# Four graph layers in one launch: the passage from the attention pass to the second gather pass rewritten

## The chip, the cores and the metric

The kernel runs on one core of a Trainium2 chip. Its engines are TensorE (PE in the profile), VectorE (DVE), ScalarE (ACT), GpSimd (POOL) and SyncE (SP). The metric is the device time of one launch in microseconds.

## The reference

A graph has 6250 nodes with 128 features and 100000 edges, sorted by destination. Four layers follow one another, each as `x = x + layer(relu(layernorm(x)))`. The first two, between which the change lies, are:

```python
def _L0_gnn_ref(feature, Wq, Wk, Wv, Wscale, src, dst):
...
    scores = jnp.einsum('ehd,ehd->eh', q[src], k[dst]) * D ** (-0.5)
    mx = jax.ops.segment_max(scores, dst, num_segments=N)
    ex = jnp.exp(scores - mx[dst])
    den = jax.ops.segment_sum(ex, dst, num_segments=N)
    a = ex / den[dst]
    msg = v[src] * a[:, :, None]
    ft = jax.ops.segment_sum(msg, dst, num_segments=N)
    rst = (ft.reshape(N, H * D) @ Wscale.T).reshape(N, H, IN)
    return rst.sum(axis=1) + feature
def _L1_gnn_ref(x, edge_index, edge_attrs, W1_w, W1_b):
...
    deg_inv = jnp.where(deg > 0, 1.0 / jnp.sqrt(deg), 0.0)
    norm = deg_inv[from_] * deg_inv[to_]
    x_i = x[from_]
    x_j = x[to_]
    m_j = norm[:, None] * (x_j + x_j * x_i @ W1_w.T + W1_b)
    out = jax.ops.segment_sum(m_j, to_, num_segments=n)
    out = jnp.where(out >= 0, out, NEG_SLOPE * out)
```

The third layer multiplies by one of eight relation matrices and a sigmoid gate for each edge and sums over the edges, the fourth does so without the gate.

## The kernel before

All is float32. Nodes lie in 49 tiles of 128 (`NODE_TILES`). Edges lie in 784 tiles of 128 (`EDGE_TILES`), one tile to a step; 48 more steps (`EXTRA`) serve edge tiles that cross into another node tile. There are four gather passes, one for each layer. In each, GpSimd issues indirect DMAs that fetch one row for each edge of a tile, TensorE multiplies them by a one-hot matrix of destinations, and VectorE adds the product to `SUMS` at the tile's window.

**The first pass (attention)** goes in quads of four steps: 832 gathers (`L951`), 208 quads (`QUADS`), 26 chunks of 8 quads (`SCAN`). The softmax needs the maximum over all edges of a node, so a chunk's weights are found when its eight quads have their scores, and the values are used ten quads later (`LAG`). VectorE's loop, step `s`, for quad `i = s`, `b = s - 10` and `a = s - 11`:

- `times(i)` (`L583`) multiplies gathered queries by expanded keys, `make_hotT` (`L577`) makes the matrix that expands the next keys, `total(i)` (`L591`) reduces to scores.
- `weigh(b)` (`L637`) multiplies gathered values by the weights into `vw`; four `add0` (`L656`) add quad `a`'s products from PSUM, each behind the one before it.
- Once a chunk: `row_max` (`L608`, `L609`), `turns` (`L619` to `L622`), `below_max` (`L627` to `L631`), then `lower` (`L665`), which multiplies the open window's sums by `factor`.
- Every fourth quad `near_windows` (`L648`) loads 16 registers.

ScalarE makes the one-hot images of the value product (`make_hot`, four `L1073` and one `L1076`), copies the weights' four columns beside the values (`columns`, `L1082`), moves the row maxima (`enter` `L1092`, `split` `L1099`), takes the exponential (`L1105`), copies the turned weights from PSUM to the SBUF tile `weight` (`L1109`) and makes the factor (`L1117`). TensorE expands keys (`expand`, `L1347`) and makes the value products (`value`, `L1388`, four matmuls, shown as eight), each into a PSUM bank of its own. The images for `value` are double-buffered in `onehot`. The loops are written out step by step; each engine's order is the order of the code, and semaphores join the engines.

**Between the passes.** GpSimd divides `SUMS` by the softmax sums (`p0_in`, `L963`, 13 batches of four tiles), TensorE turns them (`L1425`) and multiplies by `wsT` (`L1432`), ScalarE copies the turned batches (`turned_copy`, `L1161`), VectorE adds the product to `X` (`node_add`, `L753`) and takes statistics (`L761`). When all 49 tiles have theirs, VectorE finishes the layer norm (`norm_stats` `L386` to `L391`, ScalarE's root `L1009`, `norm_scale` `L396`, `L397`), then `dinv`, the inverse root of the degree (`L770`, `L771`), and its copy into the last column of the table `Tst` (`L780`). `H` = relu of the normalised `X` is made by ScalarE for 26 tiles (`L1167`) and by VectorE for 23 (`L778`, `L783`); VectorE multiplies four parts of it by `dinv` into `Tst` (`L787`), and SyncE stores each part to `t1_d` in HBM (`L1599`). SyncE loads the relation weights `w2` and `w3` before these stores (`L1593`, `L1594`). GpSimd zeroes `SUMS` (`L958`) and begins the gathers from `t1_d` (`L932`) when all parts have landed.

**The second pass** sums the table's rows: GpSimd's gathers into a ring of eight slots, TensorE's product (`L1451`), VectorE's one-hot images (`L510`) and additions (`L710`), ScalarE's copy of the rows that the extra steps need (`keep`, `L1147`). The 48 images of the extra steps are made ahead of it. The third and fourth passes go alike, from larger tables.

## Time and profile before

| what | us |
|---|---|
| median of 3 runs (4560.33 to 4561.41) | 4560.45 |
| profiled execution | 4562.74 |
| its span | 4560.9 |
| GpSimd busy | 3154.6 (69%) |
| TensorE busy | 2942.3 (65%) |
| VectorE busy | 2403.2 (53%) |
| ScalarE busy | 1440.7 (32%) |

The profile is of one execution. Its page lists for every group of instructions how long they were busy, the mean of one and the idle time of their engine just before them with what ended it. The timeline gives instructions in order of time. The chain of work that ended last is followed back from the end. TensorE's granted clock is at one of two levels, 1.2 and 2.4 GHz; over the span it is 0.588 of the upper one.

### The profile page before, as it was taken

The numbers are of one execution on the slowest core, as the hardware profiler recorded it, in microseconds if no ns is written. First come the engines' busy times: TensorE is split into PE (matmuls) and PEld (weight loads), VectorE is DVE, ScalarE is ACT, GpSimd is POOL, SyncE is SP. The second block draws the span as 40 slices with busy tenths as digits, with TensorE's granted clock in tenths as the row PEclk, the third lists the DMA queues.
The fourth block names the chain that finished last, engine by engine and source line by source line (L and its number), as shares of the span: only waits on it lengthen the run. The fifth ranks groups of instructions, "written<-read, shape, count | busy, mean of one in ns | idle before, by whom it ended". The sixth has DMA issues, their size and how long they took to land.

```text
span 4560.9 us, 68317 instructions
## 1 busy us (share of the span) xinstructions
PE 2942.3 (65%) x9820; PEld 2060.2 (45%) x9820; DVE 2403.2 (53%) x7709; ACT 1440.7 (32%) x4393; POOL 3154.6 (69%) x3319
## 2 busy tenths in 40 slices
PE   5676667666546666666677666666668666666665
PEld 4566566556524444433444443444434344444444
DVE  4677777777644444444475444444446444444444
ACT  3344444444412222222274222222223222222221
POOL 4777777777357777777634777777772677777775
PEclk8667776777655555555586555555559555555555
DMA  5555555555132222222233121211124212122122
GB/s 163 155 158 156 156 158 156 157 154 156 42 68 53 53 53 53 53 53 53 44 125 132 53 53 52 53 53 52 53 52 182 88 53 52 52 53 52 52 53 67
DMA packets 197650, 396.55 MB, mean 87 GB/s; under 512 B 59750, under 2 KB 91774, under 8 KB 197502
## 3 DMA queue, kind: packets, MB, share of 16 engines
q0 software_dynamic: 115568, 264.75, 22.6%
q1 hardware_dynamic: 80462, 129.51, 8.8%
q8 instruction: 44, 0.72, 0.1%
q14 instruction: 104, 0.85, 0.1%
q10 hardware_dynamic: 1472, 0.72, 0.1%
HBM read 327.24 MB, written 67.50 MB: 87 GB/s over the span
## 4 chain that ended last, share of the span: by engine, by line
PE 30%; DMA 28%; issue 16%; POOL 13%; DVE 9%; DVEq 3%; ACT 1%; ACTq 0%; POOLq 0%; SPq 0%
DMA ring<-t_d,row_of 25%; PE ps L1451 18%; POOL ring L932 8%; POOL arena L951 5%; DVE SUMS L710 3%; PE ps L1347 3%; DMA arena<-qv_d,src_of 2%; PE ps L1388 2%; PE ps L1478 2%; PE ps L1479 2%; DVE SUMS L656 1%; DVEq L648 1%; PE ps L1416 1%; DVEq L710 1%; PE ps L1277 1%
## 5 line engine op out<-in xcount | busy, mean ns | idle before, releaser
L932 POOL DMA_INDIRECT ring<-t_d,row_of x2352 | 2219.9, 944 | 866.6 <-issue 394.6
L1451 PE MATMUL ps<-ring,onehot 128*128 128x128 f32 (+1 forms) x4704 | 1855.0, 498 | 1142.8 <-DVE SUMS L710 579.8
L1451 PEld LDWEIGHTS ps<-ring,onehot 128*128 128x128 f32 x4704 | 1178.6, 311 | 1820.2 <-DVE SUMS L710 968.0
L1147 ACT ACTIVATE arena<-ring 128x128 f32 (+1 forms) x2352 | 730.3, 311 | 2249.3 <-DMA ring<-t_d,row_of 2249.3
L710 DVE TENSOR_TENSOR SUMS<-SUMS,ps 128x128 f32 (+1 forms) x2352 | 679.7, 289 | 1332.0 <-PE ps L1451 1326.6
L951 POOL DMA_INDIRECT arena<-qv_d,src_of x832 | 812.2, 976 | 264.6 <-issue 221.5
L510 DVE TENSOR_SCALAR onehot<-iota_row,col 128x128 f32<-128x128 f32 x2352 | 753.7, 321 | 346.3 <-PE ps L1451 344.0
L1347 PE MATMUL ps<-big,ring 128*128 x1664 | 352.5, 378 | 252.7 <-DVE ring L577 251.6
L1347 PEld LDWEIGHTS ps<-big,ring 128*128 128x128 f32 x1664 | 304.2, 274 | 288.8 <-issue 288.1
L1388 PE MATMUL ps<-vw,onehot 128*128 128x133 f32 x1664 | 357.8, 381 | 62.8 <-DVE SUMS L656 58.2
L1073 ACT ACTIVATE onehot<-iota_row,rel_of 128x128 f32<-128x128 f32 x832 | 264.5, 389 | 359.4 <-PE ps L1388 359.4
L1388 PEld LDWEIGHTS ps<-vw,onehot 128*128 128x128 f32 x1664 | 318.4, 280 | 94.9 <-issue 77.5
L583 DVE TENSOR_TENSOR ring<-arena,ps 128x512 f32<-128x512 f32 x208 | 142.7, 686 | 219.4 <-issue 156.5
L656 DVE TENSOR_TENSOR SUMS<-SUMS,ps 128x133 f32 x832 | 236.8, 285 | 28.1 <-PE ps L1388 22.4
L1076 ACT ACTIVATE onehot<-onehot,ones 128x512 f32<-128x512 f32 x208 | 150.1, 722 | 6.7
L591 DVE TENSOR_REDUCE score<-ring 128x16 f32<-128x512 f32 x208 | 141.6, 681 | 1.8
L637 DVE TENSOR_TENSOR vw<-arena,weight 128x512 f32<-128x512 f32 x208 | 142.0, 683 | 0.0
L577 DVE TENSOR_SCALAR ring<-shared,iota_col 128x512 f32<-128x512 f32 x208 | 104.4, 502 | 6.4 <-DMA shared<-rel_d 5.8
L1478 PE MATMUL ps<-shared,hT 128*128 128x512 f32 x196 | 106.0, 623 | 0.0
L1479 PE MATMUL ps<-shared,hT 128*128 128x512 f32 x196 | 101.2, 598 | 0.0
L888 POOL TENSOR_TENSOR X<-X,hs 128x128 f32 (+1 forms) x49 | 22.1, 453 | 66.1 <-ACT hs L1017 66.1
L1201 ACT ACTIVATE arena<-ps,gate 128x128 f32<-128x128 f32 x196 | 56.0, 369 | 26.7 <-DVE gate L819 18.5
(207 smaller groups left out, 1471.9 us busy)
## 6 DMA issues: line engine op xcount, KB each, us to landing
shared<-rel_d SPq DMA_DIRECT2D x208, 256.0 KB, 3.5
t_d<-arena SPq DMA_DIRECT2D x98, 512.0 KB, 2.6
ring<-t_d,row_of POOLq DMA_INDIRECT x2352, 2.5
arena<-qv_d,src_of POOLq DMA_INDIRECT x832
qv_d<-arena SPq DMA_DIRECT2D x24, 256.0 KB, 2.1
t_d<-arena SPq DMA_DIRECT2D x3, 838.5 KB, 13.9
own<-own_d SPq DMA_DIRECT2D x104, 16.2 KB
out<-X SPq DMA_DIRECT2D x1, 1600.0 KB
```

What stands on the lines that cost most here:

```text
L510: return v.tensor_scalar(where, iota_row[:], col[:, 0, bass.ds(step, 1)], col[:, 1, bass.ds(step, 1)] if weighted else None, ALU.is_equal, ...
L656: v.tensor_tensor(to, to, ps[2 + t % QUAD][:, 0:ACCW].rearrange("p (a f) -> p a f", a=1), ALU.add).then_inc(a0["added"], 1)
L710: v.tensor_tensor(to[:, at, 0:width], to[:, at, 0:width], ps[k % RING][:, 0:width].rearrange("p (a f) -> p a f", a=1), ALU.add).then_inc(g ...
L932: g.indirect_dma_start(ring[:, k, 0:width], None, table, bass.IndirectOffsetOnAxis(ap=row_of[:, kind, s:s + 1], axis=0)).then_inc(q["rows" ...
L951: g.indirect_dma_start(held[:, t % (HOLD * QUAD), :], None, qv_d[:, :], bass.IndirectOffsetOnAxis(ap=src_of[:, t:t + 1], axis=0)).then_inc ...
L1073: a.activation(hot0[:, k, j, :], iota_row[:], ACT.Abs, scale=-1.0, bias=rel_of[:, i * QUAD + j:i * QUAD + j + 1]).then_inc(a0["distance"], 1)
L1147: a.activation(where[:, bass.ds(at, 1), 0:width], ring[:, k, 0:width].rearrange("p (a f) -> p a f", a=1), ACT.Copy).then_inc(done, 1)
L1347: ins = t.matmul(ps[i % 2][:, j * F:(j + 1) * F], hotT[:, i % 2, j * P:(j + 1) * P], K[:, bass.ds(at_win[i * QUAD + j], 1), :].rearrange(" ...
L1388: t.matmul(ps[2 + j][:, 0:ACCW], hot0[:, i % 2, j, :], vw[:, i % 2, j, :], start=True, stop=True).then_inc(a0["summed"], 1)
L1451: t.matmul(ps[k][:, 0:width], onehot[:, k, :], ring[:, k, 0:width], start=True, stop=True).then_inc(g["summed"], 1)
L1478: t.matmul(ps[b][:], hT[:, k, :], w[:, 0:half, :].rearrange("p q f -> p (q f)"), start=True, stop=True)
L1479: t.matmul(ps[b + 1][:], hT[:, k, :], w[:, half:RELS, :].rearrange("p q f -> p (q f)"), start=True, stop=True).then_inc(d["prod"], 1)
```

## The change

Four things are rewritten. (1) The softmax weights stay in PSUM: `turn_weights` puts chunk `c`'s into bank 4 or 5, and `weigh` and `columns` read them there; the SBUF tile `weight` and ScalarE's copy go. Since both engines read one bank, `columns(i)` waits for `weigh(i)` and `weigh(i)` for `columns(i - 1)`; ScalarE's `columns(b)` therefore stands behind `make_hot(b + 1)`. Value products are written two to a bank, and an addition waits for its pair. (2) The loops end at step 206; the rest of the first pass is written out, with the images of the last eight quads in six places (`tail_hot`). (3) The layer norm behind the first pass goes in three groups of tiles (`LN_PARTS`: 20, 16, 13). The table's rows come straight from `X` as relu(X * rstd * dinv + shift * dinv): ScalarE makes the first 36 tiles' between its batch copies, VectorE the last 13. `dinv` and its copy stand ahead of the batches, `H` is made by ScalarE beside the second pass, the memset of `SUMS` goes from GpSimd to VectorE, and the 48 extra images go into the pass's first 56 tiles (`FIRST`). (4) The stores of the table stand ahead of the loads of `w2` and `w3` on SyncE; the gather passes share their row semaphores.

```diff
-PARTS = [(a, min(a + 13, NODE_TILES)) for a in range(0, NODE_TILES, 13)]
-H_PARTS = 2
+LN_PARTS = [(0, 20), (20, 36), (36, NODE_TILES)]
+FIRST = 7 * RING
...
+        tail_hot = [hot0[:, 0], *plain, hot0[:, 1], hot0[:, 0], plain[0]]
...
+        weight = [ps[4 + k][:, 0:P].rearrange("p (h g) -> p g h", h=HEADS) for k in range(2)]
...
                 v.wait_ge(sm["weights"], c + 1)
                 at_least(v, a0["summed"], QUAD * (i - 1))
+                at_least(v, a0["wcol"], i)
...
-                v.wait_ge(a0["summed"], t + 1)
+                v.wait_ge(a0["summed"], t // 2 * 2 + 2)
...
-            for s in range(QUADS + LAG + 1):
+            for s in range(QUADS - 1):
...
+            for b in range(LASTQ - 3, LASTQ):
+                weigh(b)
+                add_quad(b - 1)
+            times(QUADS - 1)
+            total(QUADS - 1)
+            add_quad(LASTQ - 1)
+            row_max(LASTC)
+            turns(LASTC)
+            below_max(LASTC)
+            near_windows(LASTQ)
+            lower(LASTC)
+            weigh(LASTQ)
+            for b in range(LASTQ, QUADS):
+                if b + 1 < QUADS:
+                    weigh(b + 1)
...
-            tile_batches(v, [(1, node_add(p0, None)), (0, batch_stats(p0))])
-            v.wait_ge(p0["stats"], NODE_TILES)
-            norm_stats(1)
-            norm_scale(1)
             v.wait_ge(act_step, 4)
             link(v.reciprocal(dtmp[:, 1, :], dtmp[:, 0, :]))
             link(v.scalar_tensor_tensor(dinv[:], deg, 0.0, dtmp[:, 1, :], ALU.is_gt, ALU.mult), "dinv")
+            link(v.tensor_copy(Tst[:, :, F], dinv[:]), "t1_dinv")
...
+            for b in range(BATCHES + 1):
+                if b < BATCHES:
+                    node_add(p0, None)(b, b % 2, b // 2, size(b))
+                if due:
+                    t1_scale(*due)
+                    due = None
+                if b:
+                    batch_stats(p0)(b - 1, (b - 1) % 2, (b - 1) // 2, size(b - 1))
+                    done = min(b * TILES, NODE_TILES)
+                    for n, (first, last) in zip("abc", LN_PARTS):
+                        if done == last:
+                            v.wait_ge(p0["stats"], last)
+                            norm_stats("1" + n, first, last)
+                            due = ("1" + n, first, last)
...
+            v.wait_ge(p0["inn"], BATCHES)
+            v.memset(SUMS[:], 0.0).then_inc(s_zeroed, 1)
...
+                if 0 <= b < QUADS:
+                    a.wait_ge(sm["weights"], b // SCAN + 1)
+                    columns(b)
+                if step == 0 and 0 <= c < SCANS:
+                    split(c)
...
+            for b in range(BATCHES + 2):
+                if b < BATCHES:
+                    turned_copy(p0)(b, b % 2, b // 2, min(TILES, NODE_TILES - b * TILES))
+                for n, (first, last) in zip("abc", LN_PARTS):
+                    if b == -(-last // TILES) + 1:
+                        root("1" + n, first, last)
+                        if n != "c":
+                            work = itertools.chain(work, t1_rows("1" + n, first, last))
+                for _ in range(2 + (b > 7)):
+                    next(work, None)
...
-                    at_least(t, a0["added"], i * QUAD + j - QUAD + 1)
-                    t.matmul(ps[2 + j][:, 0:ACCW], hot0[:, i % 2, j, :], vw[:, i % 2, j, :], start=True, stop=True).then_inc(a0["summed"], 1)
+                    if j % 2 == 0:
+                        at_least(t, a0["added"], i * QUAD + j - QUAD + 2)
+                    t.matmul(ps[2 + j // 2][:, j % 2 * ACCW:(j % 2 + 1) * ACCW], hot_of(i)[:, j, :], vw[:, i % 2, j, :], start=True, stop=True).then_inc(a0["summed"], 1)
```

VectorE around the last query-key product of the first pass. Before, a register load, the product (`L583`) and the score come in the midst of additions and a weighing (`L637`) of earlier quads:

```order
L648 TENSOR_LOAD win0
L650 ISA x2
L583 TENSOR_TENSOR ring<-arena,ps1 128x512
L656 ISA
L656 TENSOR_TENSOR SUMS<-SUMS,ps2 128x133
L656 ISA
L656 TENSOR_TENSOR SUMS<-SUMS,ps3 128x133
L591 TENSOR_REDUCE score<-ring 128x4x4
L656 ISA
L656 TENSOR_TENSOR SUMS<-SUMS,ps4 128x133
L637 TENSOR_TENSOR vw<-arena,weight 128x4x128
L656 ISA
```

In the changed kernel the quads before are finished; the product is `L604`, the score `L612`, an addition `L679`, and the row maximum `L629` follows:

```order
L679 TENSOR_TENSOR SUMS<-SUMS,ps3 128x133
L604 TENSOR_TENSOR ring<-arena,ps1 128x512
L612 TENSOR_REDUCE score<-ring 128x4x4
L679 ISA
L679 TENSOR_TENSOR SUMS<-SUMS,ps2 128x133
L679 ISA
L679 TENSOR_TENSOR SUMS<-SUMS,ps2 128x133
L679 ISA
L679 TENSOR_TENSOR SUMS<-SUMS,ps3 128x133
L679 ISA
L679 TENSOR_TENSOR SUMS<-SUMS,ps3 128x133
L629 SCALAR_TENSOR_TENSOR run<-pen,ps6 128x128
```

The weighings of quads 197 to 199 have moved ahead of the last product, and the additions of 199 stand between the score and the maximum.

ScalarE between the row maxima and the factor of the last chunk. Before, images (`L1073`, `L1076`), columns (`L1082`) and the copy of the weights (`L1109`) alternate:

```order
L1073 ACTIVATE onehot<-iota_row,rel_of 128x128 x4
L1076 ACTIVATE onehot<-onehot,ones 128x512
L1092 ACTIVATE turn_v<-ps7 1x4x64
L1092 ACTIVATE turn_p<-ps7 1x4x64
L1099 ACTIVATE turn_f<-turn_m 1x128x2
L1082 ACTIVATE vw<-weight 128x4x4
L1073 ACTIVATE onehot<-iota_row,rel_of 128x128 x4
L1076 ACTIVATE onehot<-onehot,ones 128x512
L1105 ACTIVATE run<-below 128x128
L1109 ACTIVATE weight<-ps7 128x4x32
L1082 ACTIVATE vw<-weight 128x4x4
L1117 ACTIVATE factor<-ps6 128x4
```

In the changed kernel (images `L1160` and `L1164`, now in `ring` too, maxima `L1181` and `L1188`, exponential `L1194`, factor `L1201`, columns `L1171`):

```order
L1160 ACTIVATE onehot<-iota_row,rel_of 128x128 x4
L1164 ACTIVATE onehot<-onehot,ones 128x512
L1181 ACTIVATE turn_v<-ps7 1x4x64
L1181 ACTIVATE turn_p<-ps7 1x4x64
L1160 ACTIVATE ring<-iota_row,rel_of 128x128 x4
L1164 ACTIVATE ring<-ring,ones 128x512
L1188 ACTIVATE turn_f<-turn_m 1x128x2
L1160 ACTIVATE ring<-iota_row,rel_of 128x128 x4
L1164 ACTIVATE ring<-ring,ones 128x512
L1194 ACTIVATE run<-below 128x128
L1201 ACTIVATE factor<-ps6 128x4
L1171 ACTIVATE vw<-ps5 128x4x4
```

The columns of quads 197 to 199 have moved ahead, the copy of the weights is gone, and images of the last chunk stand between the moves of the maxima.

VectorE at the end of the batches between the passes. Before, the statistics of all 49 tiles, the root's use, `dinv` and its copy come after the last batch:

```order
L761 BN_STATS stats<-X 128x6
L386 TENSOR_TENSOR ln<-stats 128x49
L387 TENSOR_TENSOR ln<-stats 128x49
L388 TENSOR_TENSOR ln<-stats 128x49
L389 TENSOR_TENSOR ln<-ln 128x49
L390 TENSOR_SCALAR ln<-ln 128x49
L391 SCALAR_TENSOR_TENSOR ln<-ln 128x49
L396 RECIPROCAL rstd<-ln 128x49
L397 SCALAR_TENSOR_TENSOR shift<-ln,rstd 128x49
L770 RECIPROCAL dtmp<-dtmp 128x49
L771 SCALAR_TENSOR_TENSOR dinv<-SUMS,dtmp 128x49
L780 COPY arena<-dinv 128x49
```

In the changed kernel the first group's 20 tiles get theirs between the fifth and the seventh batch (`L803` adds a batch, `L824` and `L825` multiply by `dinv`):

```order
L811 BN_STATS stats<-X 128x6 x4
L407 TENSOR_TENSOR ln<-stats 128x20
L408 TENSOR_TENSOR ln<-stats 128x20
L409 TENSOR_TENSOR ln<-stats 128x20
L410 TENSOR_TENSOR ln<-ln 128x20
L411 TENSOR_SCALAR ln<-ln 128x20
L412 SCALAR_TENSOR_TENSOR ln<-ln 128x20
L803 TENSOR_TENSOR X<-X,ps4 128x512
L417 RECIPROCAL rstd<-ln 128x20
L418 SCALAR_TENSOR_TENSOR shift<-ln,rstd 128x20
L824 TENSOR_TENSOR scale1<-rstd,dinv 128x20
L825 TENSOR_TENSOR scale1<-shift,dinv 128x20
```

The layer norm's small operations now stand between the batches, and nothing of `dinv` is left among them.

## Rows read from the trace of the kernel before

**Rows 1.** Costliest groups: busy us, mean ns, idle before them.

```profile
L932 POOL DMA_INDIRECT ring<-t_d,row_of x2352 | 2219.9, 944 | 866.6 <-issue 394.6
...
L1388 PE MATMUL ps<-vw,onehot 128*128 128x133 f32 x1664 | 357.8, 381 | 62.8 <-DVE SUMS L656 58.2
...
L951 POOL DMA_INDIRECT arena<-qv_d,src_of x832 | 812.2, 976 | 264.6 <-issue 221.5
```

**Rows 2.** GpSimd's timeline: start, us, engine, line, operation, idle before.

```profile
1163.72 1.21 POOL L951 DMA_INDIRECT arena<-qv_d,src_of  x1 [0.30 <-issue]
1217.20 2.05 POOL L963 TENSOR_TENSOR onehot<-SUMS,rden 128x512 f32<-128x512 f32 x2 [52.27 <-DVE dtmp L746]
...
1233.51 1.55 POOL L963 TENSOR_TENSOR onehot<-SUMS,rden 128x512 f32 x2 [0.30 <-PE ps L1425]
1244.76 5.53 POOL L958 MEMSET SUMS<- 128x6517 f32 x1 [9.70 <-DVE dinv L771]
1280.92 0.99 POOL L932 DMA_INDIRECT ring<-t_d,row_of  x1 [30.62 <-DMA t_d<-arena]
```

**Rows 3.** VectorE's timeline, end of the first pass, same columns.

```profile
1170.62 0.69 DVE L583 TENSOR_TENSOR ring<-arena,ps 128x512 f32<-128x512 f32 x1 [4.99 <-DMA arena<-qv_d,src_of]
...
1175.37 0.41 DVE L608 TENSOR_TENSOR_SCAN run<-pen,ps 128x128 f32<-128x128 f32 x1
...
1182.93 0.29 DVE L631 TENSOR_TENSOR below<-ps,top 128x128 f32<-128x128 f32 x1
...
1186.82 0.68 DVE L637 TENSOR_TENSOR vw<-arena,weight 128x512 f32<-128x512 f32 x1
...
1214.13 0.30 DVE L656 TENSOR_TENSOR SUMS<-SUMS,ps 128x133 f32 x1 [0.21 <-DVE SUMS L656]
1214.64 0.29 DVE L656 TENSOR_TENSOR SUMS<-SUMS,ps 128x133 f32 x1 [0.21 <-DVE SUMS L656]
```

**Rows 4.** VectorE's timeline, layer norm and table rows.

```profile
1216.78 0.25 DVE L746 SCALAR_TENSOR_TENSOR dtmp<-SUMS 128x49 f32<-128x49 f32 x1
1222.38 0.69 DVE L753 TENSOR_TENSOR X<-X,ps 128x512 f32<-128x512 f32 x1 [5.36 <-PE ps L1432]
...
1241.32 0.25 DVE L386 TENSOR_TENSOR ln<-stats 128x49 f32<-128x49 f32 x1
...
1244.73 5.62 DVE L780 COPY arena<-dinv 128x49 f32<-128x49 f32 x1
1250.39 5.98 DVE L778 TENSOR_SCALAR arena<-X,rstd,shift 128x128 f32<-128x128 f32 x23
1256.41 1.69 DVE L783 TENSOR_SCALAR arena<-arena 128x2944 f32<-128x2944 f32 x1
1258.13 6.90 DVE L787 TENSOR_TENSOR arena<-arena,dinv 128x1664 f32<-128x1664 f32 x4
```

**Rows 5.** Chain that ended last: start, us, what.

```profile
1163.72 6.82 DMA arena<-qv_d,src_of
...
1265.06 15.60 DMA t_d<-arena
```

**Rows 6.** TensorE's timeline: value products of one quad each.

```profile
1160.35 1.15 PE L1388 MATMUL ps<-vw,onehot 128*128 128x133 f32 x8 [0.55 <-DVE SUMS L656]
...
1209.10 2.11 PE L1388 MATMUL ps<-vw,onehot 128*128 128x133 f32 x8 [0.97 <-DVE SUMS L656]
```

**Rows 7.** ScalarE's timeline: image, columns, rows of H.

```profile
1195.25 1.28 ACT L1073 ACTIVATE onehot<-iota_row,rel_of 128x128 f32<-128x128 f32 x4 [3.20 <-PE ps L1388]
...
1197.19 0.20 ACT L1082 ACTIVATE vw<-weight 128x16 f32<-128x16 f32 x1
...
1243.96 10.11 ACT L1167 ACTIVATE arena<-X,shift,rstd 128x128 f32<-128x128 f32 x26 [0.85 <-DVE shift L397]
```

**Rows 8.** VectorE's timeline: first, fourth, eighth step of one chunk.

```profile
1089.66 0.69 DVE L583 TENSOR_TENSOR ring<-arena,ps 128x512 f32<-128x512 f32 x1 [1.12 <-issue]
...
1107.97 0.69 DVE L583 TENSOR_TENSOR ring<-arena,ps 128x512 f32<-128x512 f32 x1 [1.73 <-issue]
...
1126.44 0.69 DVE L583 TENSOR_TENSOR ring<-arena,ps 128x512 f32<-128x512 f32 x1 [1.73 <-DMA arena<-qv_d,src_of]
```

**Rows 9.** ScalarE's timeline: factor in the third step of that chunk.

```profile
1105.32 0.17 ACT L1117 ACTIVATE factor<-ps 128x4 f32<-128x4 f32 x1 [4.03 <-PE ps L1380]
```

**Rows 10.** SyncE's timeline: the four stores of the table.

```profile
1260.06 8.79 SPq L1599 DMA_DIRECT2D t_d<-arena  x4
```

211 lines of the change are left out of this document (148 added, 63 removed).

## The prediction

> **What bounds the kernel now.** I read the page's list of costliest groups first, for the engine that never rests. GpSimd issues 832 gathers in the first (attention) pass and 784 in each later pass. A gather takes 976 ns and 944 ns there, and the idle time before them comes to 0.3 us each [rows 1]: GpSimd paces every pass, one gather each 1.28 us in the first (5.1 us for a quad of four steps, 40.9 us for a chunk of eight quads) and 1.25 us later. So a microsecond counts only where GpSimd stands still. Its timeline shows one such hole where the diff works: the last gather of the first pass ends at 1164.93, the first of the second pass starts at 1280.92, and between them GpSimd does 13 small products and a memset (5.53) [rows 2]. These 116.0 us are what the change can shorten. The last 980 us of the second pass follow GpSimd at its own pace, so the end moves with the hole's end, one for one.
>
> The VectorE timeline divides the hole. From 1164.9 to the last addition's end at 1214.93 the last chunk is finished [rows 3]. Up to 1265.03 come projection, layer norm and the table's rows [rows 4]. From the last row written to the first gather 15.6 us go to the table's store, and 0.27 to the wake-up [rows 2, 5].
>
> **The steady first pass.** The new ScalarE order puts the copy of the weight columns behind the building of the next one-hot image, and that build waits for the previous value product. So value product, image, columns, next value product become one cycle: 2.11 us at the lower TensorE level or 1.15 at the upper [rows 6], 2.14 for the image and the columns (1195.25 to 1197.39) [rows 7], some 0.1 to 0.2 for the hand-overs: 4.4 us low, 3.5 us high, 4.0 us at the mean product of 1.72 (357.8 us over 208 quads, [rows 1]). GpSimd's quad lasts 5.1 us. But a chunk's first three quads cost more than that: before, the VectorE steps of one chunk start at 1089.66, the fourth step at 1107.97 (18.3 us for three), and the wait of 1.73 us for the gathers at 1126.44, in its eighth step, shows that it then caught up [rows 8]. With cycles of 4.0 the other five take 20.0, with their share of one register load (1.73, [rows 8]) at most 21.7: 38.3 to 40.0 against 40.9. I take 0, and the gather's own buffers cover a quad or two of lag. If every cycle ran at the lower level, five cost 22.2 and the third step starts its value product 2.4 us later (the image of 2.0 and the columns now follow the factor at 1105.32, [rows 9]): that is the slow rival below. The weights read from PSUM cost the weighing nothing: the product with a PSUM input takes 0.69 us in the same shape, the weighing 0.68 [rows 3, 8].
>
> **The last chunk, step by step.** (1) Quads 197 to 199 are now weighed, multiplied and added before the last query-key product instead of after it. VectorE has done its part of the loop at about 1165.6; a register load (1.73) and two additions at 0.51 each [rows 3] bring the value product of 197 to 1169.0; that of 198 follows one low cycle later at 1173.4; its four additions end the block at 1176.5. The last product, which ran at 1170.62 when its gather had landed [rows 3], now runs there: +5.9. (2) From it to the row maximum took 4.75 us (1170.62 to 1175.37), now 0.6 + 0.6 + four additions 2.0 = 3.2, since nothing is weighed there: the maximum starts at 1179.7, +4.3. (3) Maximum to the end of "below" took 7.85 us; about 0.45 of it goes, an image that ScalarE no longer has in the way: end at 1187.1. (4) From there the exponential, its transpose, the drop, the factor and the two multiplications by it come one after the other, seven operations of 0.2 to 0.6 us, which I put at 2.4 (between 2.0, if the hand-overs are short, and the 3.6 that the old way took to its first weighing at 1186.82, [rows 3]); so the first weighing stands at 1189.5. (5) Then weigh 0.6, columns 0.2, two matmuls 1.05: first addition at 1191.5. The images of five quads are ready, so VectorE paces the rest, 32 additions x 0.51 = 16.3, six weighings x 0.6 = 3.6 and one register load 1.7: end at 1213.1. Before, a quad took 3.08 us here, 2.11 for the value product and 0.97 for what the product waited for [rows 6]. **Term 1: 1214.93 - 1213.1 = -1.8 us.** Its ends: with the upper TensorE level in (1) about 2 less for each of the two cycles, -5; with 0.7 us of hand-over more at each of eight quads, +4.
>
> **Layer norm and table, against the old clock.** Before: 48.0 us from 1217.03 to 1265.03. Removed: the copy of the degree column, 5.62, which ended when GpSimd's memset of SUMS did (1244.76 + 5.53) [rows 2, 4]; it now runs while TensorE fills its pipe up to 1222.38, as do the reciprocal and dinv (0.75), and the memset goes to VectorE behind the last row, where the store covers it (5.5 on GpSimd; at the rate of the relu row, 1.69 for 2944, 3.7; the cover is about 12). Removed too: 14.6 us of rows, relu and four products by dinv (5.98, 1.69, 6.90) [rows 4]. Added on VectorE: for the first two groups of tiles six statistics operations (1.55) and four of scaling (0.9), 4.9 in all; two more small products in the last group, 0.5; 13 rows x 0.26 = 3.4; relu on 1664 elements, 1.0 (1.7 if it goes at the rate of the old products by dinv). ScalarE waits for each group's statistics in its own order, and the turned copies of later batches stand behind that wait: at the first group the copy comes 1.7 us after VectorE could use its result, at the second 0.8: +2.5. Sum: 48.0 - 5.65 - 0.75 - 14.6 + 4.9 + 0.5 + 3.4 + 1.0 + 2.5 = 39.3. **Term 2: -8.7 us.** ScalarE's own share is just as late: 36 rows at 0.39 (10.11 / 26, [rows 7]); 22 fit between the batches, 14 follow the last root: 5.5 us after 1250.9, so 1256.4 beside VectorE's 1256.3.
>
> **The store.** 49 tiles left in 20.6 us (1260.06 to 1280.66), so 0.42 us a tile [rows 5, 10]. The first group's 20 tiles can start at about 1248.5, the other 29 at 1256.4. The queue is then busy without a break, 1248.5 + 49 x 0.42 = 1269.1; old distance from last row to landing 15.6, new 12.8. **Term 3: -2.8 us.** The two weight loads of 0.5 MB each, which stood ahead of the first pass's last gathers, now follow the stores on the same queue and run beside the first gathers. In the old place the last gather took 6.82 us from issue to landing under them [rows 5]; the ring of eight slots holds 10 us, so nobody waits: 0, at most 3. The 48 one-hot images built beside the first 56 tiles add 0.28 to a VectorE that has 0.6 of work per 1.25: 0, at most 48 x 0.03 if each holds up a gather as in the first pass (976 against 944, [rows 1]). The H rows on ScalarE (0.39 beside 0.31) fit likewise.
>
> **Sum:** -1.8 - 8.7 - 2.8 = -13.3. The first gather starts at 1267.6. The profiled execution took 4562.74 (span 4560.9 and 1.8 around it) and would take 4549.4; the median of the runs, 4560.45, lies 2.3 below it, so 4547.1.
>
> **Rivals.** A: *the last chunk gets longer.* Everything in (1) hangs on ScalarE and TensorE answering each other at the lower level while VectorE waits; with the hand-overs at their upper bound term 1 is +4 and the time 4553. For it: TensorE shows 2.11 for all products from 1164 to 1213 [rows 6]. Chance 0.14. B: *VectorE and GpSimd block one another in the first group's statistics.* The small copy that took 5.62, until the memset was over, shows that the two can exclude each other [rows 2, 4]. The first group's statistics (about 1231.7 to 1234.8) fall into GpSimd's products of 1.05 us, of which three remain then: +3.2, 4550. Chance 0.11. The Trainium skill, SBUF — State Buffer, section Who interferes with whom, states that a VectorE instruction with two SBUF inputs contends with a GpSimd instruction that reads SBUF, the later one blocking fully; the row of the copy agrees for a copy, and no row here shows it for two inputs. C: *the first pass gets slower.* One mechanism: the new cycle of value product, image and columns exceeds what GpSimd leaves. It decides when a chunk costs more than 40.9 us; with all cycles low, 18.3 + 22.2 + 1.2 for the late third step is 41.7, 0.8 us more for 25 chunks, of which 1 us hides in the buffers: +19, with the sum above +5.7, time 4566. Against it: the mean product is 1.7, not 2.11. Chance 0.06. D: *more is gained*: upper level in (1), ScalarE's unrolled rows at the 0.32 of an image's parts (1.28 / 4, [rows 7]) and no stall at the groups: -20, 4541. Chance 0.14. E: *the change does not do what it says*, because another transfer or wait holds the first gather: within 9 us of before. Chance 0.05. The forecast, 4543 to 4550, has 0.5.
>
> **Numbers.** 4539 to 4556 holds forecast, A, B and D, less their tails. A measurement of this kernel can tell about 0.2%, 9 us, from no change. Faster by more: forecast, B, D and a part of A, 0.80; within: the rest of A, E and a little of C, 0.14; slower: C, 0.06.
>
> **What would show it.** GpSimd's first gather of the second pass at about 1267.6, its last of the first at 1165 as before (C wrong). The last query-key product of the first pass at about 1176, the row maximum at 1179 to 1180, the last addition near 1213. No VectorE operation of 5 us behind the layer norm; last row of the table near 1254.5 (1256.3 less term 1). First store issued some 8 us ahead of the second. If GpSimd's gathers in the first pass show idle times above 0.3 us, or its last ends past 1170, the first part is wrong; if the first gather stands later than 1272, terms 2 or 3 are.

## The result, and the profile after

The changed kernel takes 4536.24 us (median of five runs, 4535.34 to 4538.41); the kernel before, timed beside it, 4561.41 (4560.33 to 4564.11). The ratio is 0.9946, 95% interval 0.9936 to 0.9957: 25.2 us less. The forecast was 4547.1, 4539 to 4556. The sign and the place were right, the size was not: about half the gain lies where the forecast had put 0, in the steady first pass.

The costliest groups of the changed kernel, to be read beside [rows 1] (busy us, mean ns, idle before them); L1010 and L1029 are the gathers that stood on L932 and L951:

```profile
L1010 POOL DMA_INDIRECT ring<-t_d,row_of x2352 | 2219.5, 944 | 866.7 <-issue 435.5 <-PE ps L1593 279.1 <-DMA t_d<-arena 150.8
L1593 PE MATMUL ps<-ring,onehot 128*128 128x128 f32 (+1 forms) x4704 | 1855.1, 498 | 1121.7 <-DVE SUMS L760 637.3 <-DMA ring<-t_d,row_of 371.2 <-issue 93.0
...
L1029 POOL DMA_INDIRECT arena<-qv_d,src_of x832 | 797.9, 959 | 262.2 <-issue 238.2 <-DVE vw L659 11.6 <-DMA qv_d<-arena 6.0
```

The gathers of the first pass take 959 ns in the mean where they took 976: 797.9 us for the 832, 14.3 less. Idle time before them falls from 264.6 to 262.2. The later gathers and the products beside them have not moved. GpSimd's timeline (start, us, what, idle before it), beside [rows 2]:

```profile
1146.33 0.95 POOL L1029 DMA_INDIRECT arena<-qv_d,src_of  x1 [0.30 <-issue]
1195.92 2.06 POOL L1041 TENSOR_TENSOR onehot<-SUMS,rden 128x512 f32<-128x512 f32 x2 [48.65 <-DVE dtmp L796]
...
1210.18 1.05 POOL L1041 TENSOR_TENSOR onehot<-SUMS,rden 128x512 f32 x1 [0.27 <-issue]
...
1219.89 0.40 POOL L1041 TENSOR_TENSOR onehot<-SUMS,rden 128x128 f32<-128x128 f32 x1 [0.63 <-PE ps L1567]
1250.24 0.98 POOL L1010 DMA_INDIRECT ring<-t_d,row_of  x1 [29.95 <-DMA t_d<-arena]
```

The first pass begins at 93.19 (94.11 before) and its last gather ends at 1147.28 (1164.93 before): 1054.1 us, 16.7 less. The hole behind it, up to the first gather of the second pass, is 103.0 us where it was 116.0: 13.0 less, beside a forecast of 13.3. Together with the 0.9 of the earlier beginning the second pass starts 30.7 us earlier. At the end of the span 27.4 are left. Of the 3.3 lost, 1.5 go in the second pass and the table behind it (1158.9 us from first gather to first gather before, 1160.4 here); the twelve executions below that have the changed kernel's instructions there lie between 1158.5 and 1162.6, and the two that have the old ones at 1158.1 and 1160.4, so the change need not be the cause. The other 1.8 I did not follow. VectorE at the end of the first pass, beside [rows 3], and behind it, beside [rows 4]:

```profile
1159.46 0.68 DVE L604 TENSOR_TENSOR ring<-arena,ps 128x512 f32<-128x512 f32 x1
...
1162.49 0.41 DVE L629 TENSOR_TENSOR_SCAN run<-pen,ps 128x128 f32<-128x128 f32 x1
...
1169.37 0.29 DVE L652 TENSOR_TENSOR below<-ps,top 128x128 f32<-128x128 f32 x1
...
1172.11 0.69 DVE L659 TENSOR_TENSOR vw<-arena,ps 128x512 f32<-128x512 f32 x1
...
1193.36 0.30 DVE L679 TENSOR_TENSOR SUMS<-SUMS,ps 128x133 f32 x1 [0.21 <-DVE SUMS L679]
```

```profile
1197.07 0.97 DVE L818 COPY arena<-dinv 128x49 f32<-128x49 f32 x1
...
1210.23 1.05 DVE L409 TENSOR_TENSOR ln<-stats 128x20 f32<-128x20 f32 x1
...
1217.03 0.69 DVE L803 TENSOR_TENSOR X<-X,ps 128x512 f32<-128x512 f32 x1 [2.65 <-PE ps L1574]
...
1231.53 0.24 DVE L417 RECIPROCAL rstd<-ln 128x13 f32<-128x13 f32 x1 [0.35 <-ACT ln L1086]
...
1232.43 3.42 DVE L845 TENSOR_SCALAR arena<-X,scale 128x128 f32<-128x128 f32 x13
1235.88 1.09 DVE L848 TENSOR_SCALAR arena<-arena 128x1664 f32<-128x1664 f32 x1
1238.40 5.49 DVE L850 MEMSET SUMS<- 128x6517 f32 x1 [1.43 <-issue]
```

ScalarE's last rows of the table and SyncE's stores, beside [rows 7] and [rows 10]:

```profile
1231.33 5.48 ACT L1273 ACTIVATE arena<-X,scale 128x128 f32<-128x128 f32 x14
```

```profile
1229.36 9.58 SPq L1742 DMA_DIRECT2D t_d<-arena  x3
```

The copy of the degree column takes 0.97 where it took 5.62, rows and relu end at 1236.97, the memset has gone to VectorE at 5.49. Three stretches of the hole can be compared, in us:

| | before | changed | forecast |
|---|---|---|---|
| last gather's end to last addition's end | 50.0 | 46.4 | 48.2 |
| last addition's end to the table's last row | 50.1 | 43.3 | 41.4 |
| last row to the first gather | 15.9 | 13.3 | 13.1 |

### The profile page after: what moved, and what is told of

Read it like the earlier page. It is cut to its first block, busy times and chain, and to the rows that moved or that the text cites. A ratio compares the mean times of both kernels' runs of the same rounds, so it can differ in the third digit from the quotient of the medians.

```text
span 4533.5 us, 67991 instructions
## 1 busy us (share of the span) xinstructions
PE 2923.6 (64%) x9820; PEld 2030.9 (45%) x9820; DVE 2410.1 (53%) x7718; ACT 1458.9 (32%) x4428; POOL 3134.3 (69%) x3318
## 4 chain that ended last, share of the span: by engine, by line
PE 34%; DMA 24%; issue 14%; DVE 11%; POOL 10%; ACT 4%; DVEq 2%; ACTq 0%; SPq 0%; POOLq 0%
DMA ring<-t_d,row_of 23%; PE ps L1593 18%; POOL ring L1010 10%; PE ps L1520 5%; PE ps L1476 5%; DVE SUMS L760 4%; PE ps L1620 2%; PE ps L1621 2%; ACT onehot L1160 2%; DVE SUMS L679 1%; ACT onehot L1164 1%; DVE ring L598 1%; DVEq L760 1%; PE ps L1558 1%; DVEq L670 1%
## 5 line engine op out<-in xcount | busy, mean ns | idle before, releaser
L1010 POOL DMA_INDIRECT ring<-t_d,row_of x2352 | 2219.5, 944 | 866.7 <-issue 435.5
L1029 POOL DMA_INDIRECT arena<-qv_d,src_of x832 | 797.9, 959 | 262.2 <-issue 238.2
L1476 PE MATMUL ps<-big,ring 128*128 x1664 | 343.0, 371 | 171.4 <-DVE ring L598 165.6
L1520 PE MATMUL ps<-vw,onehot 128*128 128x133 f32 x1624 | 320.0, 357 | 160.2 <-ACT vw L1171 97.3
L1476 PEld LDWEIGHTS ps<-big,ring 128*128 128x128 f32 x1664 | 294.6, 267 | 219.0 <-issue 219.0
L1520 PEld LDWEIGHTS ps<-vw,onehot 128*128 128x128 f32 x1624 | 280.6, 255 | 192.6 <-ACT onehot L1164 130.4
L1160 ACT ACTIVATE onehot<-iota_row,rel_of 128x128 f32<-128x128 f32 x812 | 257.9, 388 | 258.3 <-PE ps L1520 258.3
L679 DVE TENSOR_TENSOR SUMS<-SUMS,ps 128x133 f32 x832 | 238.1, 286 | 83.1 <-PE ps L1520 76.3
L604 DVE TENSOR_TENSOR ring<-arena,ps 128x512 f32<-128x512 f32 x208 | 142.5, 685 | 143.3 <-issue 87.8
L1164 ACT ACTIVATE onehot<-onehot,ones 128x512 f32<-128x512 f32 x203 | 146.5, 722 | 6.6
L612 DVE TENSOR_REDUCE score<-ring 128x16 f32<-128x512 f32 x208 | 141.6, 681 | 1.9
L659 DVE TENSOR_TENSOR vw<-arena,ps 128x512 f32<-128x512 f32 x208 | 141.3, 679 | 1.4 <-ACT vw L1171 1.3
L598 DVE TENSOR_SCALAR ring<-shared,iota_col 128x512 f32<-128x512 f32 x208 | 106.8, 514 | 6.5 <-DMA shared<-rel_d 5.9
L1171 ACT ACTIVATE vw<-ps 128x16 f32<-128x16 f32 x208 | 36.9, 177 | 112.6 <-DVE vw L659 107.9
## 6 DMA issues: line engine op xcount, KB each, us to landing
own<-own_d SPq DMA_DIRECT2D x104, 16.2 KB
```

Source lines behind the costliest of these rows:

```text
L679: v.tensor_tensor(to, to, ps[2 + t // 2 % 2][:, o:o + ACCW].rearrange("p (a f) -> p a f", a=1), ALU.add).then_inc(a0["added"], 1)
L1010: g.indirect_dma_start(ring[:, k, 0:width], None, table, bass.IndirectOffsetOnAxis(ap=row_of[:, kind, s:s + 1], axis=0)).then_inc(q["rows" ...
L1029: g.indirect_dma_start(held[:, t % (HOLD * QUAD), :], None, qv_d[:, :], bass.IndirectOffsetOnAxis(ap=src_of[:, t:t + 1], axis=0)).then_inc ...
L1160: a.activation(hot[:, j, :], iota_row[:], ACT.Abs, scale=-1.0, bias=rel_of[:, i * QUAD + j:i * QUAD + j + 1]).then_inc(a0["distance"], 1)
L1476: ins = t.matmul(ps[i % 2][:, j * F:(j + 1) * F], hotT[:, i % 2, j * P:(j + 1) * P], K[:, bass.ds(at_win[i * QUAD + j], 1), :].rearrange(" ...
L1520: t.matmul(ps[2 + j // 2][:, j % 2 * ACCW:(j % 2 + 1) * ACCW], hot_of(i)[:, j, :], vw[:, i % 2, j, :], start=True, stop=True).then_inc(a0[ ...
```

## The experiments

Two questions: what made the gathers of the first pass shorter, and what each part of the change is worth in the hole. The theory (P in the expectations) for the first: the old weighing, with both its inputs in SBUF, stretched gathers, and with the weights in PSUM it does not. The rivals: ScalarE's copy of the weights and its waits made the old pass long (Q), or the pass was never longer and all lies in the hole (R).

### The weights in PSUM alone, and with the new last chunk

The kernel before with one part of the change (label e1_psum_weights): besides these lines the value products go two to a bank, and the columns stand behind the weighing, as in the change's diff.

```diff
-                                weight[:, c % 2, j * QUAD:(j + 1) * QUAD, :].unsqueeze(3).to_broadcast([P, QUAD, HEADS, HDIM]),
+                                weight[c % 2][:, j * QUAD:(j + 1) * QUAD, :].unsqueeze(3).to_broadcast([P, QUAD, HEADS, HDIM]),
...
-                t.transpose(ps[7][:, 0:P], run[:], ident[:]).then_inc(sm["turned_w"], 1)
+                t.transpose(ps[4 + c % 2][:, 0:P], run[:], ident[:]).then_inc(sm["weights"], 1)
...
-                a.activation(weight[:, c % 2].rearrange("p g h -> p h g"),
-                             ps[7][:, 0:P].rearrange("p (h g) -> p h g", h=HEADS), ACT.Copy).then_inc(sm["weights"], 1)
```

> The kernel before with one part of the change alone: the softmax weights stay in PSUM, the weighing and the columns read them there, the value products go two to a bank. The old last chunk, the old normalisation and the old order of loads and stores are kept. Theory P (the gathers of the first pass were stretched by the weighing while both its inputs came from SBUF): the 832 gathers of pass 1 fall from a mean of 976 ns to 957 to 962, the pass is 12 to 16 us shorter, and the time is about 4561.4 - 14 = 4547 (4545 to 4550). Rival R (the gain of the change lies all in the hole between the passes and in the last chunk): the mean stays at 974 to 978, the time at 4559 to 4563. In both the hole between the last gather of pass 1 and the first of pass 2 stays at 114 to 118.

The same with the last chunk written out as in the changed kernel (label e6_psum_tail):

```diff
-            for s in range(QUADS + LAG + 1):
+            for s in range(QUADS - 1):
...
+            for b in range(LASTQ - 3, LASTQ):
+                weigh(b)
+                add_quad(b - 1)
+            times(QUADS - 1)
+            total(QUADS - 1)
...
```

> The kernel before with the weights in PSUM and the last chunk's steps written out anew, but with the old normalisation and loads and stores in the old order. Against the kernel with the weights in PSUM alone this is the last chunk's order by itself. The prediction's first term says 1.8 us less; the trace of the changed kernel, in which the last addition ends 3.6 us earlier behind the last gather than before, says 3 to 4 less; the rival of the prediction (the last chunk gets longer) says 5 to 9 more. So 4545 by the term, about 4543.5 by the trace, about 4554 by the rival, if the weights alone give 4547.

Measured: 4554.5 us (4551.8 to 4556.9) and 4544.2 (4541.7 to 4546.4), the kernel before beside them 4559.7 (4556.6 to 4563.3). The first pass's gathers, in the order of the two kernels:

```profile
L954 POOL DMA_INDIRECT arena<-qv_d,src_of x832 | 798.1, 959 | 263.5 <-issue 236.2 <-DVE vw L639 13.1 <-DMA qv_d<-arena 6.0
```

```profile
L999 POOL DMA_INDIRECT arena<-qv_d,src_of x832 | 799.5, 961 | 263.4 <-issue 234.9 <-DVE vw L657 13.1 <-DMA qv_d<-arena 6.0
```

So the gathers do become short with the weights alone (959), and the pass with them: 1055.6 us, 15.2 less. Yet the time fell by 5, not 14. Most of the rest is given back behind the last gather, where the expectation had seen no change: the hole is 122.7 us where it was 116.0, the last addition ends 58.5 us behind the last gather instead of 50.0. (The other 3 or so lie in the executions compared: the traced one of this kernel took 10.5 less than the traced one of the kernel before.) TensorE's timeline in that chunk shows why:

```profile
1172.50 2.11 PE L1391 MATMUL ps<-vw,onehot 128*128 128x133 f32 x8 [2.29 <-ACT vw L1086]
1176.85 2.11 PE L1391 MATMUL ps<-vw,onehot 128*128 128x133 f32 x8 [2.24 <-ACT vw L1086]
```

One quad each 4.35 us, 2.11 for the value product and 2.24 for ScalarE's image and columns, which now stand behind it; in the kernel before a quad cost 3.08 here. This is the cycle that the prediction worked out as 4.4 at the lower TensorE level and looked for in the steady pass. There it does not show, since GpSimd's quad is longer still; it bites where no gather is left to wait for. The new last chunk is what pays for it: in the second kernel the last addition stands 46.8 behind the last gather, 11.7 less than with the weights alone, and the time is 10.3 lower, where the expectation had 2 to 4. Some 5 of such a distance can be scatter, as the section on the last chunk shows, so the 10.3 of the times is the safer number. The two parts together leave the chunk 3.2 us shorter than in the kernel before: one costs 8.5 there and the other takes 11.7 off.

### One operand's place

In the changed kernel ScalarE copies the turned weights to SBUF again; in one kernel the weighing reads the copy (label e2_weigh_sbuf), in the other (label e2_copied_only) nobody does. The second is this diff without its last pair of lines:

```diff
+                a.wait_ge(sm["turned_w"], c + 1)
+                at_least(a, a0["weighed"], SCAN * (c - 1))
+                at_least(a, a0["wcol"], SCAN * (c - 1))
+                a.activation(weight_s[:, c % 2].rearrange("p g h -> p h g"),
+                             ps[4 + c % 2][:, 0:P].rearrange("p (h g) -> p h g", h=HEADS), ACT.Copy).then_inc(sm["weights"], 1)
...
-                                weight[c % 2][:, j * QUAD:(j + 1) * QUAD, :].unsqueeze(3).to_broadcast([P, QUAD, HEADS, HDIM]),
+                                weight_s[:, c % 2, j * QUAD:(j + 1) * QUAD, :].unsqueeze(3).to_broadcast([P, QUAD, HEADS, HDIM]),
```

> The changed kernel, but ScalarE copies the turned weights of each chunk to SBUF again, and the weighing of VectorE reads them from there (the columns still read PSUM). Theory P (the weighing's second SBUF input stretches the gathers): gathers of pass 1 back to a mean of 973 to 979, pass 1 longer by 12 to 16, time 4536.2 + 14 = 4550 (4547 to 4553). Rival Q (the operand's place is nothing, ScalarE's copy and its wait are what the old first pass paid for): the same 4550, and the kernel with the copy alone has it too. Rival R (neither matters for the gathers): 4535 to 4539.

> The changed kernel, with ScalarE's copy of the turned weights to SBUF and its waits, one in each chunk as in the kernel beside it, but the weighing reads the weights from PSUM as in the changed kernel, so nobody uses the copy. Theory P: gathers of pass 1 keep a mean of 957 to 962, time 4536 to 4539 (one more step of ScalarE in the last chunk costs 0 to 2). Rival Q (the copy and its waits made the old first pass longer): 4547 to 4553, mean 973 to 979. The difference of the two kernels is the place of one operand alone: P says 12 to 16 us, Q says 0.

Measured on one chip: 4553.5 us (4549.6 to 4556.2) with the weighing from SBUF, 4538.5 (4537.1 to 4542.4) with the copy alone. The gathers of the first and of the second:

```profile
L1030 POOL DMA_INDIRECT arena<-qv_d,src_of x832 | 811.8, 976 | 264.6 <-issue 213.9 <-DVE vw L660 32.3 <-DVE ring L605 6.7
```

```profile
L1030 POOL DMA_INDIRECT arena<-qv_d,src_of x832 | 797.5, 958 | 262.9 <-issue 235.2 <-DVE vw L660 14.9 <-DMA qv_d<-arena 6.0
```

976 against 958 ns; first pass 1070.4 against 1054.4 us, hole 104.7 and 104.4. The two kernels differ in the place of one operand, and it is worth 15.0 us. Q and R are out.

### What an added instruction does to a gather

The changed kernel with 92 more VectorE instructions of 128x512 in the first pass, ahead of the weighing; their result is used nowhere. Three forms (labels f_two_sbuf, f_one_psum, f_one_sbuf):

```diff
+                if step in (3, 4, 5, 6) and 16 <= b < QUADS:
+                    more_work(b)
...
+                v.tensor_tensor(hT[:], K[:, 0:4, :], K[:, 4:8, :], ALU.mult)
...
+                v.tensor_tensor(hT[:].rearrange("p j (h d) -> p j h d", h=HEADS),
+                                K[:, 0:4, :].rearrange("p j (h d) -> p j h d", h=HEADS),
+                                weight[b // SCAN % 2][:, b % SCAN * QUAD:(b % SCAN + 1) * QUAD, :].unsqueeze(3).to_broadcast([P, QUAD, HEADS, HDIM]),
+                                ALU.mult)
...
+                v.tensor_scalar(hT[:], K[:, 0:4, :], iota_col[:, 0:1], None, ALU.is_equal)
```

> The changed kernel with one more VectorE instruction of 128x512 ahead of the weighing in four of eight steps of a chunk, 92 in all, in the middle of the first pass, where VectorE has idle time (about 1 us a quad): a product of two inputs that both lie in SBUF, written where nobody reads. Theory P (what stretches the gathers is a second SBUF input of VectorE): the old weighing cost 13.8 us in 208, 0.066 each, so 92 cost 6 us: the gathers of pass 1 together 804 +- 2 instead of 797.9 us, the pass 5 to 8 longer. If only VectorE's load counts, this kernel and the one with the PSUM input are longer by the same. If it was something special to the weighing's own tiles, none is.

> As the kernel with 92 products of two SBUF inputs, but the second input of each is the chunk's weights in PSUM, spread as the weighing spreads them. Theory P: no stretch, the gathers of pass 1 together 797 to 800 us, the pass within 1 us of the changed kernel's 1054.1, unless VectorE becomes late. If VectorE's load counts: 5 to 8 more, as beside it.

> As the two before, but each of the 92 is a comparison of one SBUF input of 128x512 with a column, SBUF to SBUF, as the one-hot images of VectorE are made. In the changed kernel the gathers beside those images are 0.036 us longer each in the mean (239 of them), of which it is open whether the image is the cause. If it is: 92 x 1.15 x 0.036 = 4 us more, the gathers together about 802. If one SBUF input is free, as theory P has it in its plain form: 797 to 800.

Timed once each: 4580.6, 4589.9 and 4555.8 us, on a chip where the kernel before took 4576.2. The gathers of the changed kernel without added work (e8_last_product below, which differs in the last chunk alone) take 799.6 us there. The gathers of the three:

```profile
L1040 POOL DMA_INDIRECT arena<-qv_d,src_of x832 | 814.8, 979 | 278.2 <-issue 243.3 <-DVE vw L660 16.2 <-DVE ring L605 7.0
```

```profile
L1043 POOL DMA_INDIRECT arena<-qv_d,src_of x832 | 799.3, 961 | 297.0 <-issue 230.5 <-DVE vw L660 46.9 <-DVE ring L605 7.9
```

```profile
L1040 POOL DMA_INDIRECT arena<-qv_d,src_of x832 | 808.1, 971 | 264.8 <-issue 244.9 <-DMA qv_d<-arena 6.0 <-DVE vw L660 5.8
```

Two SBUF inputs: 15.2 us more in 92 instructions, over twice what was expected. The expectation had spread the old weighing's cost evenly over its 208. In the traces it is borne by few of them: 69 gathers started while an old weighing ran and were held up, 1.20 us in the mean, and 52 while one of the 92 added products ran, 1.24 in the mean, which is 15.5 us above 0.945 each. One PSUM input: nothing (799.3). From SBUF to SBUF with one tensor input: 8.5 more. The sums of the gathers follow the form of the instruction. The passes are 1087.0, 1090.3 and 1066.9 us, where 1058.3 is that of the kernel without added work. In the first two the expectations of 5 to 8 more and of within 1 missed, because VectorE had no microsecond a quad to give: with 0.68 more in nearly half of the quads the gathers' idle time grows from 264.7 to 278.2 and 297.0 (46.9 us of it behind the weighing in the second), and the pass is as long without the stretch as with it. So these two show what stretches a gather, not what a stretch costs. In the third the added instruction is shorter (0.48), the idle time stays at 264.8, and the pass is 8.6 longer: the 8.5 of the gathers, one for one, as in the pair above.

The rows show how. Four gathers, each with the VectorE instruction that was running when it started: the old weighing in the kernel before, the new one in the changed kernel, the added product of two SBUF inputs, and the added comparison.

```profile
310.32 1.30 POOL L951 DMA_INDIRECT arena<-qv_d,src_of  x1 [0.30 <-issue]
```

```profile
310.12 0.68 DVE L637 TENSOR_TENSOR vw<-arena,weight 128x512 f32<-128x512 f32 x1
```

```profile
412.49 0.95 POOL L1029 DMA_INDIRECT arena<-qv_d,src_of  x1 [0.32 <-issue]
```

```profile
412.27 0.68 DVE L659 TENSOR_TENSOR vw<-arena,ps 128x512 f32<-128x512 f32 x1
```

```profile
299.62 1.29 POOL L1040 DMA_INDIRECT arena<-qv_d,src_of  x1 [0.30 <-issue]
```

```profile
299.41 0.69 DVE L671 TENSOR_TENSOR hT<-big 128x512 f32<-128x512 f32 x1
```

```profile
333.59 1.09 POOL L1040 DMA_INDIRECT arena<-qv_d,src_of  x1 [0.31 <-issue]
```

```profile
333.38 0.48 DVE L671 TENSOR_SCALAR hT<-big,iota_col 128x512 f32<-128x512 f32 x1
```

Take the end of each pair: weighing 310.80, gather 311.62, so 0.82 apart; added product 300.10 and 300.91, 0.81; comparison 333.86 and 334.68, 0.82. An ordinary gather lasts 0.945. It is as if a gather has to wait some 0.13 us after its start until the running instruction is over, and then needs its other 0.82. Between 300 and 1000 us of each trace I took every such pair, the instruction begun before the gather and still running 0.18 us into it: 45 pairs of the old weighing, 39 of the added product, 37 of the comparison, and in all of them the gather ends 0.81 to 0.83 behind the instruction. In 80 pairs of the new weighing, 24 of the added product with a PSUM input and 42 of the sums over SBUF (L612, a reduction) the gather keeps its 0.942 to 0.958. An instruction that starts behind the gather's start stretches none: 115 gathers beside the old weighing, mean 0.946. The Trainium skill, SBUF — State Buffer, section Who interferes with whom, has this rule: a VectorE instruction with two SBUF inputs contends with a GpSimd instruction that reads SBUF (a gather reads its row numbers there), one with at most one SBUF input does not unless it runs in a two-port mode, the later of the two blocks fully, and a reduction never contends. The rows agree for the product of two inputs, for the one with a PSUM input and for the reduction; whether the comparison runs in such a mode, no row says (it takes 0.48 where the product of the same shape takes 0.69). In one point they differ: the page infers that a product of two SBUF inputs leaves the issue of transfers alone, since it takes only the read side, and here it holds up an indirect gather just as the comparison does.

The transposed images (L598) work from SBUF to SBUF too, and among 37 such pairs of theirs in the changed kernel 25 are stretched and 12 not (mean duration 1.048). One of each kind, the gather and its image:

```profile
551.11 1.16 POOL L1029 DMA_INDIRECT arena<-qv_d,src_of  x1 [0.30 <-issue]
```

```profile
550.97 0.48 DVE L598 TENSOR_SCALAR ring<-shared,iota_col 128x512 f32<-128x512 f32 x1
```

```profile
820.14 0.95 POOL L1029 DMA_INDIRECT arena<-qv_d,src_of  x1 [0.31 <-issue]
```

```profile
820.05 0.54 DVE L598 TENSOR_SCALAR ring<-shared,iota_col 128x512 f32<-128x512 f32 x1
```

What parts them is the lead, the time by which the image starts ahead of the gather. It is 0.138 in the first pair and 0.086 in the second (unrounded starts). In all 25 stretched pairs it is 0.09 or more, and the image takes its usual 0.48. In the 12 others it is below 0.09; there the gather keeps its 0.95, and it is the image that grows, up to 0.54. The two further executions of the changed kernel part at the same place (28 pairs and 12, 23 and 9). So each can hold up the other, and 0.09 us of lead decides which. All 121 pairs above have a lead of more than 0.11, which is why none of them is an exception. Of the 11.7 us by which the changed kernel's 832 gathers still exceed 0.945 each, 8.2 fall on gathers that overlap an image. So I halved the images (label e10_half_images):

```diff
-                v.tensor_scalar(hotT[:, i % 2, :], relB[:, i % 2, :], iota_col[:, 0:1], None, ALU.is_equal).then_inc(q0["hot"], 1)
+                half = QUAD * P // 2
+                v.tensor_scalar(hotT[:, i % 2, 0:half], relB[:, i % 2, 0:half], iota_col[:, 0:1], None, ALU.is_equal).then_inc(q0["hot"], 1)
+                v.tensor_scalar(hotT[:, i % 2, half:], relB[:, i % 2, half:], iota_col[:, 0:1], None, ALU.is_equal).then_inc(q0["hot"], 1)
```

> The changed kernel, but each transposed one-hot image of the first pass is made by two VectorE instructions of 128x256 and not one of 128x512. Traces so far: a gather is longer only where an instruction that works from SBUF to SBUF is already running when it starts: 1.10 us beside such an image, 1.28 to 1.30 beside a product of two SBUF inputs, 0.947 beside one with a PSUM input, and 0.947 beside those that start later. If what counts is how long the instruction goes on after the gather's start, a half image stretches half as much or not at all: the 832 gathers together 792 to 795 instead of about 799, pass 1 shorter by 3 to 6. If any overlap costs the same: 799 or more, and VectorE's added 13 us (208 x 0.06) make pass 1 the same or a little longer.

4553.5 us (4551.0 to 4557.8), 13.9 more than the changed kernel beside it (4539.6), and not an improvement:

```profile
L1031 POOL DMA_INDIRECT arena<-qv_d,src_of x832 | 797.6, 959 | 278.8 <-issue 229.5 <-DVE vw L661 32.8 <-DVE keep_at L578 6.3
```

```profile
L1029 POOL DMA_INDIRECT arena<-qv_d,src_of x832 | 796.9, 958 | 264.6 <-issue 236.5 <-DVE vw L659 13.7 <-DMA qv_d<-arena 6.0
```

A gather beside a running half image takes 0.96 (first half) and 1.01 (second) in the mean instead of 1.048, but there are twice as many to meet, and the sum stays (797.6 and 796.9). What it costs is VectorE's time: a half image takes 0.366 us, so a pair costs 0.73 instead of 0.52. That is 45 us over the pass and not the 13 expected, and the gathers' idle time rises from 264.6 to 278.8, 32.8 of it behind the weighing.

### The last chunk and the loads

The changed kernel once more, on the chip of the next kernels (labels after_again and after_third, two chips):

> The changed kernel itself, on the same chip as the three beside it, so that differences of a few us can be read: 25 us under the kernel before, the last gather of pass 1 to the first of pass 2 103 to 105 us.

> The changed kernel once more, beside the kernel with both small edits on the same chip. Its last query-key product began 12.2 and 16.2 us behind the last gather in two executions, so another value between 10 and 17 is expected; the stretch from that product's start to the last sum's end should be 34 to 35 us again, since no wait on the gathers is in it.

4539.6 us (4535.3 to 4542.1) and 4542.1 (4536.2 to 4544.4), the kernel before 4560.6 and 4565.9 beside them. In the first of the two the expectation missed: 21.0 us under the kernel before and not 25, and a hole of 107.8 where 103 to 105 were expected. The last query-key product of the second execution, and of the third:

```profile
1165.29 0.68 DVE L604 TENSOR_TENSOR ring<-arena,ps 128x512 f32<-128x512 f32 x1
...
1199.63 0.30 DVE L679 TENSOR_TENSOR SUMS<-SUMS,ps 128x133 f32 x1 [0.21 <-DVE SUMS L679]
```

```profile
1160.52 0.68 DVE L604 TENSOR_TENSOR ring<-arena,ps 128x512 f32<-128x512 f32 x1
...
1194.42 0.29 DVE L679 TENSOR_TENSOR SUMS<-SUMS,ps 128x133 f32 x1 [0.21 <-DVE SUMS L679]
```

It starts 12.2, 16.2 and 10.8 us behind the last gather in the three executions of one kernel, and from there to the end of the last addition come 34.2, 34.6 and 34.2. The scatter is the step or so by which VectorE trails the gathers when they end. In the second execution the clock granted to TensorE in the last 20 us of the gathers was 0.66, in the other two 0.84; more was not tried on that. So the last addition stands 46.4, 50.9 and 45.0 behind the last gather (50.0 before), and the first term of 1.8 cannot be told from the 3.6 of the table above. From the product on, the chunk is 10.1 us shorter than the old one's 44.3 and starts some 5 to 10 later.

Can the product stand earlier? Label e8_last_product:

```diff
-            for b in range(LASTQ - 3, LASTQ):
-                weigh(b)
-                add_quad(b - 1)
+            weigh(LASTQ - 3)
+            add_quad(LASTQ - 4)
+            weigh(LASTQ - 2)
             times(QUADS - 1)
             total(QUADS - 1)
-            add_quad(LASTQ - 1)
+            add_quad(LASTQ - 3)
             row_max(LASTC)
+            weigh(LASTQ - 1)
             turns(LASTC)
+            add_quad(LASTQ - 2)
             below_max(LASTC)
+            add_quad(LASTQ - 1)
...
-            for b in range(LASTQ - 3, LASTQ):
-                value(b)
+            value(LASTQ - 3)
             turn_scores(LASTC)
+            value(LASTQ - 2)
             turn_row(LASTC)
+            value(LASTQ - 1)
             turn_back(LASTC)
```

> The changed kernel with another order of the last steps: the last query-key product stands behind the weighing of quad 198 and not behind the sums of quad 198 on VectorE, the scores are turned behind the value products of quad 197, and the sums of quads 197 to 199 lie in the waits of the last softmax (idle stretches of 1.41, 1.84 and 1.81 us in the changed kernel). The product starts 12.2 us behind the last gather now, and its rows are there after 5.7 (the kernel before). If the last chunk hangs on that product, it starts at 7 to 8, the last sum ends 3 to 5 us earlier, and the time is 4532 to 4534. If the sums then only end later (VectorE's work from there on is the same), 4535 to 4538.

4551.0 us (4549.6 to 4553.6), ratio to the kernel before 0.9943 (0.9930 to 0.9957), that is the changed kernel's. The product starts 7.6 us behind the last gather, as expected, but the last addition, expected 3 to 5 earlier than the changed kernel's 46.4, ends at 49.2:

```profile
1159.67 0.68 DVE L604 TENSOR_TENSOR ring<-arena,ps 128x512 f32<-128x512 f32 x1
...
1166.39 0.69 DVE L640 TENSOR_TENSOR_SCAN turn_f<-turn_p,turn_v 1x260 f32<-1x260 f32 x1 [2.08 <-ACT turn_p L1184]
...
1172.42 0.16 DVE L648 COPY ends_max<-ps 128x2 f32<-128x2 f32 x1 [2.29 <-PE ps L1502]
...
1201.03 0.29 DVE L679 TENSOR_TENSOR SUMS<-SUMS,ps 128x133 f32 x1 [0.21 <-DVE SUMS L679]
```

The waits in the softmax grew (2.08 and 2.29 us, 1.41 and 1.84 in the changed kernel) although additions now lie between its steps: a value product stands ahead of each step on TensorE. With the softmax steps first on TensorE and ScalarE (label e9_chain_first):

```diff
             turn_scores(LASTC)
-            value(LASTQ - 2)
             turn_row(LASTC)
-            value(LASTQ - 1)
+            value(LASTQ - 2)
             turn_back(LASTC)
+            value(LASTQ - 1)
...
-            enter(LASTC)
+            make_hot(LASTQ + 2)
+            enter(LASTC)
             columns(LASTQ - 1)
-            make_hot(LASTQ)
+            make_hot(LASTQ + 3)
             split(LASTC)
-            make_hot(LASTQ + 2)
+            make_hot(LASTQ)
```

> As the kernel with the last query-key product moved ahead, whose last sum ended 2.9 us later behind the last gather than in the changed kernel although its product started 4.6 earlier: there TensorE took value products, and ScalarE an image, ahead of the steps of the softmax. Here these steps come first on TensorE and ScalarE. If the loss came from that: turns' wait back from 2.08 to about 1.0, ends_max's from 2.29 to about 1, the last sum 43 to 44.5 us behind the last gather (46.4 in the changed kernel), and the time 2 to 3 under the changed kernel's. If VectorE's own work is what ends the chunk: the last sum at 46 to 47, the time the same.

4537.2 us (4535.7 to 4539.5), 2.4 under the changed kernel beside it, with ranges that overlap. Product at 6.0, last addition at 45.9; one wait is gone, the other grew to 2.70 where about 1.0 was expected, and the last addition stands outside the 43 to 44.5 that the softmax steps' order was to give, next to the 46 to 47 of VectorE's own work:

```profile
1155.69 0.68 DVE L604 TENSOR_TENSOR ring<-arena,ps 128x512 f32<-128x512 f32 x1
...
1163.02 0.69 DVE L640 TENSOR_TENSOR_SCAN turn_f<-turn_p,turn_v 1x260 f32<-1x260 f32 x1 [2.70 <-ACT turn_p L1184]
...
1166.68 0.15 DVE L648 COPY ends_max<-ps 128x2 f32<-128x2 f32 x1
...
1195.30 0.29 DVE L679 TENSOR_TENSOR SUMS<-SUMS,ps 128x133 f32 x1 [0.21 <-DVE SUMS L679]
```

The product comes 5 to 10 us earlier than in the changed kernel, and from it to the last addition are 39.9 us instead of 34.2: VectorE owes the sums of three quads either way, and most of what the product gains they take back. Then the store (label e7_loads_ahead):

```diff
+            sp.wait_ge(q0["hot"], QUADS)
+            sp.dma_start(w2, W2.rearrange("r d f -> d r f")).then_inc(s_rel_w, 16)
+            sp.dma_start(w3, W3.rearrange("r d f -> d r f")).then_inc(s_rel_w, 16)
             t1 = t1_d.rearrange("(t p) f -> p t f", p=P)
             sp.wait_ge(dve_step, mark["t1_dinv"])
...
-            sp.wait_ge(q0["hot"], QUADS)
-            sp.dma_start(w2, W2.rearrange("r d f -> d r f")).then_inc(s_rel_w, 16)
-            sp.dma_start(w3, W3.rearrange("r d f -> d r f")).then_inc(s_rel_w, 16)
```

> The changed kernel with one part undone: the loads of the two layers' weights stand again ahead of the table's stores in SyncE's queue. The prediction gave all of the store's shortening, its third term of 2.8 us (15.9 to 13.1 from the last write to the first gather), to the stores of the first groups running ahead of the last one, and nothing to the loads. If so: the time within 0.5 us of the changed kernel's and the last write to the first gather 13 to 13.5. If the loads' order is what shortened it: 2 to 3 us more. With the rival in between, that the loads now collide with the stores: less than the changed kernel.

4535.0 us (4532.6 to 4540.8), 4.6 under the changed kernel beside it, with ranges that overlap. The last row is written at 1237.98 and the first gather follows 12.0 us later, where it is 13.1 to 13.4 in the three executions of the changed kernel. Both expected values missed (the same time within 0.5, and 13 to 13.5); it is the third case of the expectation, in which the loads behind the stores collide with them, that fits:

```profile
1250.03 0.98 POOL L1010 DMA_INDIRECT ring<-t_d,row_of  x1 [28.74 <-DMA t_d<-arena]
```

Both small edits together (label e11_both):

> The changed kernel with the softmax steps first in the last chunk, and with the two layers' weights loaded ahead of the table's stores. If both gains are real (2.4 and 4.6 us in the medians of the runs before, each within their spread): 4 to 7 us under the changed kernel beside it, the last write to the first gather 12 to 12.5, the last sum 43 to 46 behind the last gather. If both were the scatter of the last chunk: within 2 us of the changed kernel.

4535.8 us (4534.6 to 4536.3) beside 4542.1 (4536.2 to 4544.4) for the changed kernel; the ratios to the kernel before are 0.9932 (0.9919 to 0.9946) and 0.9948 (0.9934 to 0.9961). The traced executions, 4533.9 and 4534.4, do not show the 6 us: last row to first gather 12.5 against 13.4, last addition 45.3 behind the last gather against 45.0. About one microsecond belongs to the loads, measured twice. That this kernel is faster by more than that, or only scatters less, stays open.

## Why the prediction was right and wrong

**What bounds the kernel** held: the time followed the start of the second pass, and the gathers of the later passes did not move.

**The steady first pass** is the step that failed. The prediction said that the weights read from PSUM "cost the weighing nothing" and took 0. It looked at the weighing's own duration, and at whether the new cycle would be longer than GpSimd's quad; that the cycle fits was right (rival C did not come). It did not ask what the weighing costs others. Its own first rows gave the question: 976 ns for these gathers and 944 for the later ones, 27 us over 832, and the prediction even charged 0.03 us a gather for another purpose. The weighing from PSUM takes 14 of them away, and the pair with one operand moved measured 15.0 us. With these 14 to 16 in the sum the forecast would have been 4531 to 4533; 4536.2 came.

**The last chunk** (-1.8; measured -3.6 in one trace, +0.9 and -5.0 in the two others). The working held in its places, counted from the last gather's end: product at 12.2 (11.6 forecast), maximum at 15.2 (14.8), first weighing at 24.8 (24.6); the rest took 21.6 where 23.6 were forecast. Rival A did not come. What it missed is that the two parts of the change oppose each other here: +8.5 for the weights in PSUM, -11.7 for the order, of which it saw the sum.

**Layer norm and table** (-8.7, measured -6.8): the term was mis-sized by 1.9. The chunk's end to the last row takes 50.1 us in the kernel before and with the weights alone, 49.6 with the new last chunk, and 43.3, 43.8 and 43.3 in the changed kernel. The trace shows where the rest is: VectorE waits 2.65 (the row at 1217.03), 0.80 and 1.18 us for TensorE's products between batches, behind ScalarE's wait for the group's statistics, 4.6 in all where 2.5 were allowed. Rival B came in small: one statistics operation of the first group took 1.05 instead of 0.20 (1210.23), its two inputs in SBUF, beside GpSimd's product of 1210.18 to 1211.23. It had been priced at 3.2. The copy of the degree column, moved into a gap, costs nothing: from the last addition's end to the first batch's addition are 7.4 us in both kernels. On one chip the kernel with the copy alone, which has the new layer norm and store, took 4538.5 and the one with the old ones 4544.2, so the two terms together were worth 5.7 there, where the forecast had 11.5.

**The store** (-2.8, measured -2.6 against the trace of before): right in size by luck. Two kernels with the old stores show 14.1 and 14.2 and not 15.9 from last row to first gather, two with the new stores on the same chip 13.6 and 14.1, and with the loads in their old place the changed kernel shows 12.0 and 12.5. So the groups stored ahead of the last one are worth about 1 to 2, and the loads' new place, taken as 0, costs about 1: most of the 2.6 lies in the one execution of the kernel before.

## What to carry over

Where an engine paces a kernel by many short instructions of equal work, compare their mean duration between stages: a few per cent more in one stage can be a neighbour's doing, and if it is, it counts over the whole stage. For VectorE beside GpSimd's gathers the question is where the inputs lie: a second input in PSUM instead of SBUF cost VectorE nothing here (0.68 us either way) and gave the stretch back. An operand moved for one reason can pay elsewhere, and a rewrite that looks like the gain may be what keeps another part's cost away, so undo the parts one by one before naming the cause.

## What the runs showed of the hardware

An indirect gather of GpSimd does not slow down in proportion to VectorE's load. It waits at one point, about 0.13 us behind its start, for the end of a VectorE instruction that already runs from SBUF to SBUF, a product of two inputs or a comparison of one, and then takes its usual 0.82: 121 of 121 pairs within 0.81 to 0.83. Which of the two waits goes by the lead: where the VectorE instruction starts less than 0.09 ahead of the gather, the gather is as short as ever and the instruction is the longer one (0.48 grows to 0.54). An instruction with a PSUM input, a reduction, or one that starts after the gather leaves it at 0.942 to 0.962. In the later passes the one-hot images of 128x128 also go from SBUF to SBUF, 0.30 each in the mean, but of some 660 between 1400 and 2300 us of the changed kernel none begins more than 0.02 ahead of a gather's start, and those gathers last 0.944 in the mean. And the same kernel can differ by 5 us in one place from execution to execution, here the backlog at the end of the first pass; in one of the three the granted clock of the 20 us before was lower (0.66 against 0.84), and whether that is the cause is not shown.
